# A post-norm decoder block on one core: value products of the attention laid out in column groups of 32, denominators spread by one more matmul

## The chip, the cores and the metric

The kernel runs on one core of one Trainium2 chip. The metric is the device time of one execution in microseconds (us), lower is better. TensorE multiplies matrices, VectorE and ScalarE work element by element, GpSimd (POOL in the profile) helps VectorE, and SyncE (SP) issues the transfers.

## The reference

Four sequences (B = 4) of 512 tokens with 128 channels pass through one block: a selective state-space scan with 16 states, cross-attention to 154 context rows with 16 heads of 8 channels, and a mixture of 8 experts of which 2 are used for a token. After each of the three a residual is added and a layernorm taken. Cut to what matters here:

```python
def _L0_xattn_ref(x, cond, q_w, q_b, kv_w, kv_b, proj_w, proj_b):
    q = (x @ q_w + q_b).reshape(B, N, H, hd).transpose(0, 2, 1, 3)      # H = 16, hd = 8
    kv = (cond @ kv_w + kv_b).reshape(B, condN, 2, H, hd)               # condN = 154
    k = kv[:, :, 0].transpose(0, 2, 1, 3)
    v = kv[:, :, 1].transpose(0, 2, 1, 3)
    attn = jax.nn.softmax(jnp.einsum('bhnd,bhmd->bhnm', q * scale, k), axis=-1)
    out = jnp.einsum('bhnm,bhmd->bhnd', attn, v)
    return out.transpose(0, 2, 1, 3).reshape(B, N, C) @ proj_w + proj_b
x = _layernorm(x + _L0_attn_ref(x, ...))        # the scan
x = _layernorm(x + _L0_xattn_ref(x, ctx_768, ...))
x = _layernorm(x + _L0_ffn_ref(x, ...))         # the experts
```

## The kernel before

Activations lie with channels on the 128 partitions and the 512 tokens of one sequence (a batch) in the free dimension. The work of one batch is cut into three stages, and the batches are pipelined over them: in one **step** the engines do the scan of batch p (stage 1, with the small projections of stage 0), the attention of batch b = p - 1 (stage 2) and the experts of batch c = b - 1 (stage 3). `run_steps` (L336) writes out five kinds of step: step 0 has a scan only, step 1 scan and attention, steps 2 and 3 (a hardware loop over c) all three, step 4 attention and experts, step 5 experts only. In the trace they end at about 102, 209, 331, 452, 538 and 576 us.

The order inside a step is not found by the engines. `plan()` (L73) gives every task a due time, and each engine's queue is its own tasks sorted by that time (`PLAN`, L179). An engine does its queue in order, and semaphores only make it wait. So a task that waits holds everything behind it on its engine.

**The attention of a batch.** Scores are formed twice. Tasks "mx" (L819) form them with tokens on the partitions, 3 heads to a PSUM bank, for VectorE to take the maxima; "mt" turns the maxima, which go by DMA as extra rows into the query tile `qs`. Tasks "st" (L840) then form the scores again with context rows on the partitions, the maximum subtracted by the added rows, in bf16 parts, into the one bank psS2. ScalarE's "p" (L529) writes their exponential to one of three buffers `pt`. Task "pv" (L862) multiplies them, in fp32, by the values. There are 20 items of st, p and pv for a batch (`ST_ITEMS`, L39): for each group r of 4 heads first one item for the last 26 context rows of the 4 heads (s = 0; its four st products are 32 columns wide and lie in four quadrants), then one item for each head's first 128 rows. PE's order is st(i+1), pv(i), st(i+2), pv(i+1), and so on. Since psS2 is one bank, st(i+1) waits for p(i).

**Value products before.** `vp` holds for each head a stationary tile of 128 columns that is zero but for 8 columns of values and 8 columns of ones, 64 columns further. All ten products of a half g (8 heads) add up in one bank psH[g]: rows 0 to 63 are the unnormalised outputs of 8 heads, rows 64 to 127 the denominators, each already repeated over the 8 channels of its head. `vr` is the same for the remaining context rows. Task "v" on VectorE (L659) fills both from PSUM, with 4 and 16 instructions. "rden" on ScalarE (L538) turns the denominators into reciprocals with Ln and Exp(-x), 64 rows. "o" on VectorE (L694) multiplies rows 0 to 63 by them into half of `oT`. After the second half "proj" (L872) is one fp32 matmul with `p_w`, and "s2" (L698) adds the residual. Then "centre", "square", "var", "rstd" and "norm" of layernorm 1 follow in the next step, and the experts after them.

**The end of a step.** The last scan result leaves as "y" 3 (PE), "s1" (VectorE, L645), then layernorm 0 ("centre" 0, "square" 0, "var" 0, "rstd" 0, "norm" 0), which gives x1. The next step begins with "cur" (VectorE, L617, two copies: `dt` and `xcur` of the next batch), on which "u" (POOL, L429, `ub`) and "a_bar" (ScalarE) wait, and with "q" (PE, L816, then VectorE L678). The query is split into three bf16 parts ("first" and "second" on ScalarE, "rest" and "third" on POOL), stored to DRAM and loaded back spread over heads ("q_store", "q_stack", L392 to L399), and the next mx waits for these.

Two lines carry the value products and the projection:

```python
vals = vr[:, r * 128:(r + 1) * 128] if s == 0 else vp[:, (4 * r + s - 1) * 128:(4 * r + s) * 128]
mm(psH[g][:, :], vals, pt[:, i % 3, :], start=(k == 0), stop=(k == N_ST // 2 - 1)).then_inc(pv_mm, 1)
...
mm(psH[0][:, :], w("p_w"), oT[:, :], start=True, stop=True).then_inc(pj_mm, 1)
```

## Time and profile before

| | |
|---|---|
| three runs | 575.48, 576.11, 577.22 us; median 576.11 us |
| the profiled execution | 576.3 us from its first to its last instruction; no other time of it is listed |
| instructions | 4046 |
| busy time | PE 332.0 us, DVE 380.0, POOL 230.2, ACT 202.7 |
| mean granted TensorE clock | 0.753 of full speed |

How to read it: no engine is busy for the whole span, so the length comes from chains of waits between engines. A row of the timeline gives start, length, engine, line, operation, tiles and in brackets how long the engine had been idle and what released it. An fp32 matmul appears as two records (x2). The profile's 1.00 of the granted clock is 2.4 GHz, its 0.50 is 1.2 GHz.

### The profile page before, as it was taken

The numbers are of one execution on the slowest core, as the hardware profiler recorded it, in microseconds if no ns is written. First come the engines' busy times: TensorE is split into PE (matmuls) and PEld (weight loads), VectorE is DVE, ScalarE is ACT, GpSimd is POOL, SyncE is SP. The second block draws the span as 40 slices with busy tenths as digits, with TensorE's granted clock in tenths as the row PEclk, the third lists the DMA queues.
The fourth block names the chain that finished last, engine by engine and source line by source line (L and its number), as shares of the span: only waits on it lengthen the run. The fifth ranks groups of instructions, "written<-read, shape, count | busy, mean of one in ns | idle before, by whom it ended". The sixth has DMA issues, their size and how long they took to land.

```text
span 576.3 us, 4046 instructions
## 1 busy us (share of the span) xinstructions
PE 332.0 (58%) x960; PEld 130.7 (23%) x960; DVE 380.0 (66%) x586; ACT 202.7 (35%) x322; POOL 230.2 (40%) x159
## 2 busy tenths in 40 slices
PE   5420245105756855386666751956938718987785
PEld 0000001002312312243222220422313304432331
DVE  4799992908988766397989482898996415711222
ACT  3640042400225366021353572032533620465423
POOL 3486761801867644023496252063674100110000
PEclk9665575555588887596997966698879866999679
DMA  7643035230320623120211713022200110000000
GB/s 219 286 155 124 22 107 223 59 114 42 117 74 1 234 102 127 47 73 3 108 58 36 291 48 132 2 75 73 75 18 29 36 78 0 3 20 0 0 1 18
DMA packets 10561, 46.53 MB, mean 81 GB/s; under 512 B 2768, under 2 KB 4752, under 8 KB 6032
## 3 DMA queue, kind: packets, MB, share of 16 engines
q1 hardware_dynamic: 10544, 46.34, 21.7%
q8 instruction: 6, 0.10, 0.1%
q14 instruction: 11, 0.09, 0.1%
HBM read 42.76 MB, written 3.38 MB: 80 GB/s over the span
## 4 chain that ended last, share of the span: by engine, by line
PE 28%; DVE 25%; issue 23%; DMA 9%; POOL 8%; ACT 5%; SPq 1%; DVEq 1%; POOLq 0%; ACTq 0%
DVE hst L635 12%; DMA qs<-q_parts 6%; DVE bbar L630 5%; PE psM L902 5%; PE psU L889 4%; PE psS L831 3%; DVE hc L643 3%; POOL hpair L442 2%; PE psH L871 2%; DVE mx L685 2%; PE psU L871 2%; POOL ub L436 2%; PE psG L899 2%; POOL hpair L446 1%; PE psY L792 1%
## 5 line engine op out<-in xcount | busy, mean ns | idle before, releaser
L442 POOL TENSOR_TENSOR hpair<-hc 128x512 f32<-128x512 f32 x32 | 47.0, 1469 | 173.1 <-DVE hc L643 173.1
L436 POOL TENSOR_TENSOR ub<-bcb,xcur 128x512 f32<-128x512 f32 x64 | 99.7, 1574 | 39.1 <-DVE xcur L625 28.2
L635 DVE TENSOR_TENSOR_SCAN hst<-abar,bbar 128x512 f32<-128x512 f32 x64 | 109.2, 1706 | 0.2
L685 DVE TENSOR_REDUCE mx<-psS 128x3 f32<-128x462 f32 (+1 forms) x96 | 53.2, 580 | 62.8 <-PE psS L831 61.5
L831 PE MATMUL psS<-ks,qs 72*128 72x154 bf16 x256 | 39.9, 287 | 91.7 <-issue 39.8
L630 DVE SCALAR_TENSOR_TENSOR bbar<-abar,ub 128x512 f32<-128x512 f32 x64 | 84.6, 1322 | 8.1 <-ACT abar L504 5.9
L533 ACT ACTIVATE pt<-psS 128x512 f32<-128x512 f32 x80 | 47.6, 595 | 82.8 <-PE psS L860 45.0
L792 PE MATMUL psY<-hpair,W 128*128 128x512 f32 x32 | 26.2, 913 | 73.7 <-POOL hpair L446 73.7
L643 DVE SCALAR_TENSOR_TENSOR hc<-hst,rA,bcb 128x512 f32<-128x512 f32 x64 | 58.5, 914 | 0.1
L831 PEld LDWEIGHTS psS<-ks,qs 72*128 72x128 bf16 x256 | 24.9, 118 | 134.0 <-issue 89.3
L563 ACT ACTIVATE gl<-psU,W 128x512 f32<-128x512 f32 x32 | 22.0, 686 | 91.1 <-PE psU L889 90.9
L889 PE MATMUL psU<-x,W 128*128 128x512 f32 x64 | 45.7, 804 | 1.7 <-ACT gl L563 1.5
L504 ACT ACTIVATE abar<-dt,W 128x512 f32<-128x512 f32 x64 | 43.4, 713 | 7.2 <-DVE xcur L625 4.0
L902 PE MATMUL psM<-gl,W 128*128 128x512 f32 x64 | 40.9, 726 | 0.0
L871 PE MATMUL psU<-pt,vp 128*128 128x512 f32 x64 | 36.5, 656 | 0.0
L871 PE MATMUL psH<-pt,vp 128*128 128x512 f32 x64 | 36.2, 659 | 0.0
L446 POOL TENSOR_TENSOR hpair<-hpair 128x512 f32<-128x512 f32 x16 | 34.3, 2141 | 1.3
L455 POOL TENSOR_TENSOR bcf<-bcf,nmp 8x512 f32<-8x512 f32 x8 | 12.2, 1521 | 50.3 <-ACT nmp L524 50.3
L860 PE MATMUL psS<-qs,ks 99*128 99x512 bf16 x64 | 27.1, 423 | 8.4 <-ACT pt L533 8.4
L750 DVE TENSOR_TENSOR gl<-gl,psG 128x512 f32<-128x512 f32 x32 | 21.8, 681 | 15.2 <-PE psG L899 15.2
L792 PEld LDWEIGHTS psY<-hpair,W 128*128 128x128 f32 x32 | 6.8, 257 | 84.9 <-POOL hpair L446 74.9
L524 ACT CAST nmp<-bcf 8x512 bf16<-8x512 f32 x8 | 4.9, 613 | 42.3 <-DVE bcf L693 42.3
(133 smaller groups left out, 440.4 us busy)
## 6 DMA issues: line engine op xcount, KB each, us to landing
bcb<-bc_rows SPq DMA_DIRECT2D x32, 1024.0 KB, 4.9
qs<-q_parts SPq DMA_DIRECT2D x12, 384.0 KB
q_parts<-qp SPq DMA_DIRECT2D x12, 128.0 KB, 1.7
ks<-k_parts SPq DMA_DIRECT2D x4, 360.0 KB
W<-in_pack SPq DMA_DIRECT2D x1, 1417.5 KB, 10.0
out_T<-dtall SPq DMA_DIRECT2D x4, 256.0 KB, 2.0
xall<-in_xT SPq DMA_DIRECT2D x1, 768.0 KB, 6.9
k_parts<-kpall SPq DMA_DIRECT2D x4, 120.0 KB, 2.0
```

The lines of the kernel that those rows point to most:

```text
L436: pool.tensor_tensor(ub[:, i % 4, :], bcb[:, k % N_BC, r, :], xcur[:, :], ALU.mult).then_inc(u_done, 1)
L442: pool.tensor_tensor(hpair[:, i % 2, :], hc[:, 2 * i % 4, :], hc[:, (2 * i + 1) % 4, :], ALU.add).then_inc(pair_done, 1)
L504: nc.scalar.activation(abar[:, i % N_ABAR, :], dt[:, :], ACT.Exp, scale=w("A", at=i, n=1)).then_inc(a_done, 1)
L533: nc.scalar.activation(pt[:, i % 3, :], psS[2][:, :], ACT.Exp).then_inc(p_done, 1)
L630: nc.vector.scalar_tensor_tensor(out=bbar[:, i % 2, :], in0=abar[:, i % N_ABAR, :], scalar=-1.0, in1=ub[:, i % 4, :], op0=ALU.add, op1=ALU ...
L635: nc.vector.tensor_tensor_scan(hst[:, i % 2, :], abar[:, i % N_ABAR, :], bbar[:, i % 2, :], 0.0, ALU.mult, ALU.add).then_inc(h_done, 1)
L643: nc.vector.scalar_tensor_tensor(out=hc[:, i % 4, :], in0=hst[:, i % 2, :], scalar=rA[:, i:i + 1], in1=bcb[:, k % N_BC, 2 + r, :], op0=ALU ...
L685: nc.vector.tensor_reduce(mx[:, tile, h0:h1], psS[i % 2][:, 0:(h1 - h0) * MC].rearrange("p (h m) -> p h m", m=MC), AX.X, ALU.max).then_inc ...
L831: last = mm(psS[i % 2][:, (h - h0) * MC:(h - h0 + 1) * MC], qs[0:9 * HD, h, tile * 128:(tile + 1) * 128], ks[0:9 * HD, h, 0:MC], start=Tru ...
L871: mm(psH[g][:, :], vals, pt[:, i % 3, :], start=(k == 0), stop=(k == N_ST // 2 - 1)).then_inc(pv_mm, 1)
L889: mm(psU[:, :], w("e_win", at=i * D, n=D), x2[:, :], start=True, stop=True).then_inc(up_mm, 1)
L902: mm(psM[:, :], w("e_wout", at=i * D, n=D), gl[:, i % N_GL, :], start=False, stop=(i == E - 1)).then_inc(dn_mm, 1)
```

## The change

The values of a head are no longer in a tile of 128 columns but in one of 32. Heads i and i + 4 of a half share the column group of 32 (j = head number modulo 4): channels at columns 0 to 7 or 8 to 15, ones in a single column, 16 or 17. A product for a head's 128 context rows writes 32 partitions of psH[g]; the products for the remaining rows keep 128 columns. The denominators now lie in two rows of each group, so ScalarE first copies the bank to SBUF (`oraw`), a new matmul with a constant 0/1 matrix `den_of` spreads them over the rows of their head in the same bank, and then Ln, Exp and the product follow, on 128 rows in place of 64. The outputs of 16 heads now lie over two tiles of 128 rows, and the projection is two matmuls with `pw`, the rows of `p_w` in the new order with zeros between, loaded by sixteen small transfers in step 0. "v" has 4 + 8 instructions in place of 4 + 16.

```diff
+    add(1, 50, "sp", "pw")
...
     for g, at in ((0, ST_AT + ST_STEP * 10 + 1.5 + O_LAG), (1, end)):
-        add(2, at, "act", "rden", g)
-        add(2, at + 1, "dve", "o", g)
-    add(2, end + 1.5, "pe", "proj")
-    add(2, end + 2.5, "dve", "s2")
+        add(2, at, "act", "oraw", g)
+        add(2, at + 0.6, "pe", "den", g)
+        add(2, at + 1.2, "act", "rden", g)
+        add(2, at + 2.2, "dve", "o", g)
+    add(2, end + 2.7, "pe", "proj")
+    add(2, end + 3.7, "dve", "s2")
...
-        vp = sb("vp", [128, HEADS * 128 + 64])
-        vr = sb("vr", [128, 4 * 128 + 64])
+        vp = sb("vp", [128, 2, 2, 4, 32])
+        vr = sb("vr", [128, 2, 2, 128])
...
-        rden = sb("rden", [64, 2, L])
-        oT = sb("oT", [128, L])
+        pw = sb("pw", [128, 2, D])
+        den_of = sb("den_of", [128, 4, 32])
+        oraw = sb("oraw", [128, 2, L])
+        rden = sb("rden", [128, 2, L])
+        oT = sb("oT", [128, 2, L])
...
+                    if t == "pw":
+                            for g in range(2):
+                                for k in range(2):
+                                    for j in range(4):
+                                        at = 64 * g + 32 * k + 8 * j
+                                        sp.dma_start(pw[32 * j + HD * k:32 * j + HD * (k + 1), g, :],
+                                                     wpack[at:at + HD, p0:p0 + D]).then_inc(pw_loaded, 16)
...
+                    elif t == "oraw":
+
+                        act.wait_ge(pv_mm, nth(b, (i + 1) * N_ST // 2 - 1, N_ST))
+                        nc.scalar.copy(oraw[:, i, :], psH[i][:, :]).then_inc(oraw_done, 1)
                     elif t == "rden":
 
-                        act.wait_ge(pv_mm, nth(b, (i + 1) * N_ST // 2 - 1, N_ST))
-                        nc.scalar.activation(rden[:, i, :], psH[i][64:128, :], ACT.Ln).then_inc(lden_done, 1)
+                        act.wait_ge(den_mm, nth(b, i, 2))
+                        nc.scalar.activation(rden[:, i, :], psH[i][:, :], ACT.Ln).then_inc(lden_done, 1)
...
-            nc.vector.memset(vr[:, :], 0.0).then_inc(zeroed, 1)
-            nc.vector.memset(vp[:, :], 0.0).then_inc(zeroed, 1)
+            nc.vector.memset(pw[:, :, :].rearrange("p g d -> p (g d)"), 0.0).then_inc(pw_zeroed, 1)
+            nc.vector.memset(vr[:, :, :, :].rearrange("p g i c -> p (g i c)"), 0.0).then_inc(zeroed, 1)
+            nc.vector.memset(vp[:, :, :, :, :].rearrange("p g i j c -> p (g i j c)"), 0.0).then_inc(zeroed, 1)
...
-                        nc.vector.tensor_tensor(oT[64 * i:64 * i + 64, :], psH[i][0:64, :], rden[:, i, :],
-                                                ALU.mult).then_inc(o_done, 1)
+                        nc.vector.tensor_tensor(oT[:, i, :], oraw[:, i, :], rden[:, i, :], ALU.mult).then_inc(o_done, 1)
...
-                        vals = vr[:, r * 128:(r + 1) * 128] if s == 0 else vp[:, (4 * r + s - 1) * 128:(4 * r + s) * 128]
-                        mm(psH[g][:, :], vals, pt[:, i % 3, :], start=(k == 0), stop=(k == N_ST // 2 - 1)).then_inc(pv_mm, 1)
+                        if s == 0:
+                            mm(psH[g][:, :], vr[:, g, r % 2, :], pt[:, i % 3, :], start=(k == 0), stop=False).then_inc(pv_mm, 1)
+                        else:
+
+                            mm(psH[g][32 * (s - 1):32 * s, :], vp[:, g, r % 2, s - 1, :], pt[:, i % 3, :],
+                               start=False, stop=(r % 2 == 1)).then_inc(pv_mm, 1)
+                    elif t == "den":
+                        if i == 0:
+                            pe.wait_ge(den_set, 3)
+                        pe.wait_ge(oraw_done, nth(b, i, 2))
+                        mm(psH[i][:, :], den_of[:, :, :].rearrange("p j c -> p (j c)"), oraw[:, i, :], start=True, stop=True).then_inc(den_mm, 1)
                     elif t == "proj":
                         pe.wait_ge(o_done, nth(b, 1, 2))
-                        mm(psH[0][:, :], w("p_w"), oT[:, :], start=True, stop=True).then_inc(pj_mm, 1)
+                        if isinstance(b, int) and b == 0:
+                            pe.wait_ge(pw_loaded, 16 * 16)
+                        mm(psH[0][:, :], pw[:, 0, :], oT[:, 0, :], start=True, stop=False)
+                        mm(psH[0][:, :], pw[:, 1, :], oT[:, 1, :], start=False, stop=True).then_inc(pj_mm, 1)
```

Three places show how the queues move. First **PE at the end of step 1**, which ends steps 2 and 3 alike; before (psY is "y" 3, psS "centre" and "var" 0, psH the projection):

```order
L860 MATMUL psS<-qs,ks 128x512
L871 MATMUL psU<-pt,vp 128x512
L792 MATMUL psY<-hpair,W 128x512
L871 MATMUL psU<-pt,vp 128x512
L797 MATMUL psS<-s,W 128x512
L802 MATMUL psS<-rstd,mean_w 128x512
L874 MATMUL psH<-oT,W 128x512
```

and now:

```order
L877 MATMUL psS<-qs,ks 128x512
L891 MATMUL psU<-pt,vp 32x512
L809 MATMUL psY<-hpair,W 128x512
L891 MATMUL psU<-pt,vp 32x512
L814 MATMUL psS<-s,W 128x512
L897 MATMUL psU<-oraw,den_of 128x512
L819 MATMUL psS<-rstd,mean_w 128x512
L902 MATMUL psH<-oT,pw 128x512
L903 MATMUL psH<-oT,pw 128x512
```

The products that add up values write 32 rows; the spreading matmul stands between "centre" 0 and "var" 0, and the projection is two.

Second **VectorE at the same place**; before:

```order
L648 SCALAR_TENSOR_TENSOR s<-xcur,onepD,psY 128x512
L696 TENSOR_TENSOR oT<-psU,rden 64x512
L700 TENSOR_TENSOR s<-psH,res 128x512
L655 TENSOR_TENSOR x<-psS,rstd 128x512
```

and now:

```order
L665 SCALAR_TENSOR_TENSOR s<-xcur,onepD,psY 128x512
L714 TENSOR_TENSOR oT<-oraw,rden 128x512
L672 TENSOR_TENSOR x<-psS,rstd 128x512
L717 TENSOR_TENSOR s<-psH,res 128x512
```

"norm" 0 (x<-psS) now stands ahead of "s2" (s<-psH). Behind both, in the next step, come the two copies of "cur".

Third **ScalarE in step 4**, around the middle of the attention; now:

```order
L562 COPY oraw<-psH 128x512
L554 ACTIVATE pt<-psS 128x512
L566 ACTIVATE rden<-psH 128x512
L568 ACTIVATE rden<-rden 128x512
L554 ACTIVATE pt<-psS 128x512 x8
L562 COPY oraw<-psU 128x512
L566 ACTIVATE rden<-psU 128x512
L568 ACTIVATE rden<-rden 128x512
```

Before, both rden instructions of the first half stood where the copy stands, ahead of p(11); now they stand behind p(11) and ahead of p(12), and wait for the spreading matmul.

## Rows read from the trace of the kernel before

**Rows 1.** The page: span, and engines' shares of the chain of waits.

```profile
span 576.3 us, 4046 instructions
...
PE 28%; DVE 25%; issue 23%; DMA 9%; POOL 8%; ACT 5%; SPq 1%; DVEq 1%; POOLq 0%; ACTq 0%
```

**Rows 2.** The chain of waits early in step 2: start us, us, what.

```profile
213.58 1.97 POOL zlog L455
...
220.62 17.77 DMA qs<-q_parts
```

**Rows 3.** Timeline at the end of step 1.

```profile
201.16 1.12 PE L792 MATMUL psY<-hpair,W 128*128 128x512 f32 x2 [1.97 <-POOL hpair L446]
...
203.13 1.12 PE L797 MATMUL psS<-s,W 128*128 128x512 f32 x2
...
206.07 1.02 PE L874 MATMUL psH<-oT,W 128*128 128x512 f32 x2
...
207.13 0.69 DVE L700 TENSOR_TENSOR s<-psH,res 128x512 f32<-128x512 f32 x1 [1.98 <-PE psH L874]
...
207.74 0.68 DVE L655 TENSOR_TENSOR x<-psS,rstd 128x512 f32<-128x512 f32 x1
...
209.36 4.16 POOL L436 TENSOR_TENSOR ub<-bcb,xcur 128x512 f32<-128x512 f32 x3 [8.26 <-DVE xcur L625]
```

**Rows 4.** Timeline of ScalarE and of PE in step 4, middle and end of the attention.

```profile
518.48 0.60 ACT L533 ACTIVATE pt<-psS 128x512 f32<-128x512 f32 x1
...
529.23 0.59 ACT L541 ACTIVATE rden<-psU 64x512 f32<-64x512 f32 x1 [1.22 <-PE psU L871]
529.85 0.63 ACT L543 ACTIVATE rden<-rden 64x512 f32<-64x512 f32 x1
```

```profile
519.13 0.39 PE L860 MATMUL psS<-qs,ks 99*128 99x512 bf16 x1 [0.65 <-ACT pt L533]
...
531.25 1.12 PE L874 MATMUL psH<-oT,W 128*128 128x512 f32 x2 [2.06 <-DVE oT L696]
```

**Rows 5.** PE's timeline in step 4, second half: the pitch of the items.

```profile
520.22 0.38 PE L860 MATMUL psS<-qs,ks 99*128 99x512 bf16 x1
...
521.30 0.38 PE L860 MATMUL psS<-qs,ks 99*128 99x512 bf16 x1
...
522.47 0.40 PE L856 MATMUL psS<-qs,ks 99*32 99x512 bf16 x4
...
523.76 0.38 PE L860 MATMUL psS<-qs,ks 99*128 99x512 bf16 x1
```

**Rows 6.** VectorE beside POOL in step 1; VectorE's L743, ns min/median/max.

```profile
188.82 1.71 POOL L436 TENSOR_TENSOR ub<-bcb,xcur 128x512 f32<-128x512 f32 x1
...
189.33 0.67 DVE L696 TENSOR_TENSOR oT<-psH,rden 64x512 f32<-64x512 f32 x1
...
189.93 1.69 DVE L635 TENSOR_TENSOR_SCAN hst<-abar,bbar 128x512 f32<-128x512 f32 x1
```

```profile
L743 DVE TENSOR_TENSOR z<-z,ws x4: 679/952/1225, 226.5 to 547.0; 8x512 f32<-8x512 f32 x4
```

**Rows 7.** Timelines of "v" and the next mx in step 2, and of SP in step 0.

```profile
224.84 1.62 DVE L675 TENSOR_TENSOR vr<-psH,W 26x8 f32<-26x8 f32 x16
...
239.20 0.64 DVE L685 TENSOR_REDUCE mx<-psS 128x3 f32<-128x462 f32 x1 [11.48 <-PE psS L831]
```

```profile
54.88 0.33 SPq L373 DMA_DIRECT2D bcb<-bc_rows  x1
80.79 0.34 SPq L367 DMA_DIRECT2D bc_rows<-bcf  x1
```

**Rows 8.** PE's timeline in step 0: an fp32 matmul with 32 columns.

```profile
25.78 1.91 PE L784 MATMUL psS<-xall,W 128*32 128x512 f32 x2
```

**Rows 9.** Busy time by windows: us, PE (x) PEld DVE ACT POOL, PEclk, DMA share, GB/s.

```profile
24.00:28.00 4.00, 4.00 (x5) 0.74 (x6) 4.00 (x5) 2.02 (x4) 0.61 (x1) 0.50 0.17 72
28.00:32.00 4.00, 2.30 (x4) 0.29 (x2) 4.00 (x4) 1.90 (x3) 3.72 (x2) 0.92 0.69 269
```

**Rows 10.** The chain of waits in step 1: one value product at 1.2 GHz.

```profile
154.11 1.71 PE psH L871 x2
```

More of the change, by code:

```diff
@@ L364, in walk @@
                 for t, i, batch, before in step_tasks("sp", p, b, c):
-                    if t == "bc":
+                    if t == "pw":
+                        if isinstance(p, int) and p == 0:
+                            p0 = cols["p_w"][0]
+                            sp.wait_ge(pw_zeroed, 1)
+                            for g in range(2):
[4 more added lines that the diff above has]
+                                                     wpack[at:at + HD, p0:p0 + D]).then_inc(pw_loaded, 16)
+                    elif t == "bc":
                         sp.wait_ge(bcf_done, nth(i))
@@ L420, in _ @@
             pool.wait_ge(w1_loaded, 16)
+            eye = ident.rearrange("p (j c) -> p j c", c=32)
+            for c0, n, i in ((0, HD, 0), (HD, HD, 1), (2 * HD, 2 * HD, 0)):
+                at = 2 * HD + i
+                pool.tensor_copy(den_of[:, :, c0:c0 + n], eye[:, :, at:at + 1].to_broadcast([128, 4, n])).then_inc(den_set, 1)
             pool.tensor_copy(sel[:, :, :], w("eye3", 96).unsqueeze(2).to_broadcast([96, E, 128])).then_inc(sel_set, 1)
@@ L664, in walk @@
                         for g in range(2):
-                            for n, i0 in ((7, 0), (1, 7)):
-                                at = g * 64 + i0 * HD
-                                nc.vector.tensor_tensor(every_136(vp, everything, g * 1024 + i0 * 136, n),
-                                                        heads(psH[0][:, at:at + n * HD]),
-                                                        heads(w("v_b", at=at, n=n * HD)), ALU.add)
+                            for i in range(2):
+                                at = (2 * g + i) * 4 * HD
+                                nc.vector.tensor_tensor(vp[:, g, i, :, i * HD:(i + 1) * HD], heads(psH[0][:, at:at + 4 * HD]),
+                                                        heads(w("v_b", at=at, n=4 * HD)), ALU.add)
                         for j in range(4):
                             rows = slice(32 * j, 32 * j + MREM)
-                            for r in range(4):
-                                o, at = r * 128 + (r % 2) * 32 + j * HD, (4 * r + j) * HD
-                                v0 = cols["v_b"][0] + at
-                                last = nc.vector.tensor_tensor(vr[rows, o:o + HD], psH[0][rows, 128 + at:128 + at + HD],
-                                                               W[rows, v0:v0 + HD], ALU.add)
+                            v0 = cols["v_b"][0]
+                            for i in range(2):
+                                at = (4 * i + j) * HD
+                                last = nc.vector.tensor_tensor(
+                                    vr[rows, :, i, 32 * j + i * HD:32 * j + (i + 1) * HD],
+                                    psH[0][rows, 128:256].rearrange("p (g c) -> p g c", g=2)[:, :, at:at + HD],
+                                    W[rows, v0:v0 + D].rearrange("p (g c) -> p g c", g=2)[:, :, at:at + HD], ALU.add)
                         last.then_inc(v_done, 1)
@@ L843, in walk @@
                         if i == 0:
-                            pe.wait_ge(ones_set, 17)
+                            pe.wait_ge(ones_set, 11)
                             if c is not None:
```

20 lines of the change are left out of this document (7 added, 13 removed).

## The prediction

> **What bounds the kernel now.** I read the page first [rows 1]: no engine holds more than 28% of the chain of waits, so a microsecond counts only where a chain passes. Then the chain itself, in order of time. It goes through the same places in each step: the end of a step (last scan result, layernorm 0), POOL's first three `ub` of the next batch, then the split of the query that stands behind them in POOL's queue, then 17.77 us of transfer `qs<-q_parts`, in which the engines run out of work [rows 2]. The transfer cannot start before the split is done, so **whatever delays the start of a step delays the whole step**. The windows, and the timelines around the two ends of the attention, show which of the changed tasks stand there.
>
> **Parts that cost nothing.** "v" on VectorE loses 8 of its 20 instructions. 16 of them take 1.62 us, 0.10 each [rows 7], so 0.8 us a batch. The next instruction that needs VectorE is a maximum, which comes after 11.48 us of idle time, released by PE, which waits for the transfer [rows 7]. I take 0; if that cover were gone it would be a gain of 0.8 us in each of four batches. The sixteen transfers of `pw` take some 0.34 us of SP each, 5.4 us, between two issues at 54.88 and 80.79 where SP has nothing else [rows 7]; 64 KB are lost among the loads of that time. If they landed in SP's busy stretch, they would cost up to 5.4 us. The clears of the set-up are shorter and `den_of` is three small copies on POOL; the first results of that stage come from ScalarE and from a transfer, which hide both. Taken as 0. The narrower weight loads are already drawn ahead of their matmuls: one item follows the other at 521.30 - 520.22 = 1.08 us [rows 5], and this is also p's 0.60 us [rows 4] plus st's 0.38 us [rows 5] plus two hand-overs of 0.05. Even a faster pv would not shorten it.
>
> **Do narrow matmuls stream faster?** The fp32 matmul with 32 columns takes 1.91 us for its two records at 1.2 GHz [rows 8], one value product with 128 columns takes 1.71 us on the chain at the same clock [rows 10]. So no: it is the 512 moving columns that count, and a gain is excluded.
>
> **1. The end of steps 1, 2 and 3.** In the trace "centre" 0 starts at 203.13 [rows 3]. The new copy (0.60, as p [rows 4]) is done by about 203.8, so the spreading matmul goes right behind "centre" 0, from 204.1 to 205.1. Ln and Exp follow (0.59 + 0.63 with 0.04 between [rows 4]), to 206.4, the product (0.69) to 207.1. "var" 0 is hardly later, because "square" 0 now comes ahead of Ln and Exp on ScalarE. The projection cannot start before 207.15. One matmul after a wait takes 1.12 us [rows 4], the second adds its streaming, which is what pv adds to an item, 1.08 - 0.22 = 0.86 (0.22: st's 512 columns in bf16, a quarter of 0.86). So "s2" starts at 209.15, where it started at 207.13 [rows 3]: **2.0 us later**. VectorE's two copies of "cur" stand behind it. "norm" 0, 0.6 us from its start to that of the next, is now already out of the way [rows 3], so `xcur` and POOL's three `ub` (until 213.52 [rows 3]) come 1.4 us later, and the split at 213.58 [rows 2] with them. The other arm ("s2", "centre" 1, "q", and the first part of the query behind layernorm 1 on ScalarE) arrives with it, since it is 2.0 later and had about 0.6 in hand. Step 4 has no new batch and no `ub`: there q itself is 2.0 later. Sum: 1.4 + 1.4 + 2.0 = **4.8 us**.
>
> **2. The end of the attention in step 4.** No scan runs beside it, and every task waits for the one before. Before: pv's end, Ln at 529.23, Exp, product, projection at 531.25 [rows 4]. Added: the copy 0.60 + 0.04, the spreading matmul 1.12 + 0.04, the second matmul of the projection 0.86: **2.7 us**, all on the path to the end.
>
> **3. The middle of the attention in step 4.** p(11) runs at 518.48, st(12) starts at 519.13 after 0.65 us of idle PE [rows 4]. Now p(11) is about 0.6 earlier and the spreading matmul takes the idle time, so st(12) stays. But p(12) now stands behind Ln and Exp, which wait for that matmul: p(12) would start at 519.56 and now starts at about 520.6. **1.05 us.** In steps 1 to 3 the same delay falls where PE waits for other work, 0.
>
> **4. Changing the width on PE.** A value product with 32 columns between two 128-column matmuls is new, and the trace has one of its kind: the four narrow score products (L856) between value products of 128 columns. From 521.30 to 523.76 two items take 2.46 us, in place of 2 x 1.08 = 2.16 [rows 5]: **0.30 us for a change to 32 columns and back**. The bounds: 0, if the narrow group costs this for other reasons, and 0.52, if both neighbours have to end before the next begins (0.38 - 0.22 and 1.02 - 0.86 from [rows 3, 5], and two weight loads of 0.1 uncovered). I take 0.30, the nearest row. The Trainium skill, page TensorEngine Tiling (Array Packing), section Key Properties, says that changing the tiling mode drains TensorE; by that rule alone the whole 0.52 would be due, and the sum 2.3 us larger. How many of these are new and on the path: in step 4 about four ahead of the item that waits for the maxima (1.2), three and a bit after it (1.0), in step 3 one ahead of the layernorm (0.3), and at the three ends of a step the last pv stands between "y" 3 and "centre" 0 (0.2 each, as "centre" also waits for "s1"). Sum **3.1 us**. The second halves of steps 1 to 3 have four or five each, but PE idles there for 1.97 us before "y" 3 [rows 3], which covers them.
>
> **5. The first product "o" of steps 1 to 3.** It read psH and took 0.67 us although POOL's `ub` ran from 188.82 to 190.53; the scan behind it, with both operands in SBUF, could not get on until POOL was done, 1.69 us in place of 1.2 [rows 6]. Now "o" has both operands in SBUF too. L743, of that kind, takes 679 ns alone and 1225 beside POOL [rows 6]. So "o" waits for 190.53, and the scan follows a whole product later, 0.6 us, on the path to "y" 3. Bounds 0 and 1.0 (a wait of a whole POOL instruction less what the scan waited already). The Trainium skill, page SBUF — State Buffer, section Who interferes with whom, has that rule: a VectorE instruction with two SBUF inputs contends with a GpSimd one that reads SBUF. By it the term stands; without it the sum would be 1.8 us smaller. 3 x 0.6 = **1.8 us**.
>
> **Sum:** 4.8 + 2.7 + 1.05 + 3.1 + 1.8 = 13.4 us, on the span of 576.3 [rows 1]: 589.7. The span is 0.2 us over the median of the runs, 576.1, so I predict **589.5 us**, 2.3% slower. With both unknown prices at their low ends it is 576.3 + 8.5, 584.6 after the 0.2; at their high ends (3.1 x 0.52 / 0.30 = 5.4, and 3.0) 593.0.
>
> **Rivals.**
>
> A. *Width changes and the port are free* (lower ends). For it: L856 is also four matmuls. 584.6 us. 12%.
>
> B. *The clock falls.* PE is granted 1.2 GHz in the attention's second halves, where it had 2.4, because its work is narrower and more broken up. Then a value product takes 1.71 us in place of 0.86 [rows 10] and an item twice 1.08; ten items after the middle of step 4 alone make +10.7, and the halves in steps 1 to 3 overrun their 2 us of slack: 600 to 615. Against it: before 28 us PE ran one 64-row matmul, then the 32-column one and a 64-column one, and the clock rose from 0.50 to 0.92 in the next window [rows 8, 9]. 10%.
>
> C. *The start of a step has more slack than I see*, and only step 4 pays: 2.7 + 1.05 + 2.2 = 5.9, so 582.0. For it: other waits in a step could absorb a delay. Against: `ub` is released by `xcur` and the split follows in 0.06 us [rows 2, 3]. 8%.
>
> D. *VectorE is what counts* (it has the most busy time), and eight fewer instructions a batch pay, while the added waits lie beside other work: 4 x 0.8 = 3.2 us, 572.9, **faster**. It decides for itself once "v" has no idle VectorE behind it. Against: 11.48 us of idle time [rows 7], and the end of step 4 has nothing beside it. 4%.
>
> **How the numbers follow.** The forecast has 66%. A measurement of this kernel can tell about 0.3% (1.7 us) from no change; the forecast, A, B and C are all slower than that. D splits between faster and no change, with a little for unforeseen shifts of the clock: faster 3%, same 3%, slower 94%. The range must leave out at most 2 in 10: 582 takes in C's value, 597 the high ends (593) and a clock that is lost for a part of a half. Outside remain most of B and D.
>
> **What would show it.** Right: "s2" starts about 2 us later after "y" 3 in steps 1 to 3, POOL's first `ub` 1.4 later; about 2.7 us more from the last pv to the projection's end in step 4; items at 1.38 us instead of 1.08 wherever a narrow pv stands between wide matmuls; the first "o" at 1.2 us or more in steps 1 to 3 but not in step 4. Wrong: items still at 1.08 (A), value products of 1.7 us late in step 4 (B), the same start of the transfer in steps 2 to 4 counted from "y" 3 (C), "v" followed directly by other work (D).

## The result, and the profile after

| | before | changed |
|---|---|---|
| median of 4 runs | 576.66 us (575.48 to 578.15) | 587.47 us (585.81 to 592.53) |
| span of the profiled execution | 576.3 us | 586.0 us (its own time 587.84) |
| instructions | 4046 | 4085 |

The ratio is 1.0193, with a 95% interval of 1.0143 to 1.0243. The change is slower by 10.8 us in the medians and 9.7 in the spans. Forecast were 13.4 on the span. The page of the changed kernel, span and shares of the chain:

```profile
span 586.0 us, 4085 instructions
...
PE 28%; DVE 26%; issue 23%; DMA 9%; POOL 8%; ACT 4%; SPq 1%; DVEq 1%; POOLq 0%; ACTq 0%
```

The shares are within a point of those before [rows 1]: the chain takes the same way and is longer. Its timeline at the end of step 1, where [rows 3] stood:

```profile
201.22 1.58 PE L809 MATMUL psY<-hpair,W 128*128 128x512 f32 x2 [2.61 <-POOL hpair L467]
202.73 1.92 PE L891 MATMUL psU<-pt,vp 128*32 128x512 f32 x2
204.57 1.40 PE L814 MATMUL psS<-s,W 128*128 128x512 f32 x2
204.68 0.59 ACT L562 COPY oraw<-psU 128x512 f32<-128x512 f32 x1 [6.41 <-PE psU L891]
205.81 1.02 PE L897 MATMUL psU<-oraw,den_of 128*128 128x512 f32 x2
206.87 0.60 ACT L566 ACTIVATE rden<-psU 128x512 f32<-128x512 f32 x1 [0.26 <-PE psU L897]
208.17 0.69 DVE L714 TENSOR_TENSOR oT<-oraw,rden 128x512 f32<-128x512 f32 x1 [4.58 <-ACT rden L568]
208.91 1.12 PE L902 MATMUL psH<-oT,pw 128*128 128x512 f32 x2 [1.12 <-DVE oT L714]
209.87 1.02 PE L903 MATMUL psH<-oT,pw 128*128 128x512 f32 x2
209.41 0.69 DVE L672 TENSOR_TENSOR x<-psS,rstd 128x512 f32<-128x512 f32 x1 [0.55 <-ACT rstd L534]
210.93 0.69 DVE L717 TENSOR_TENSOR s<-psH,res 128x512 f32<-128x512 f32 x1 [0.83 <-PE psH L903]
211.87 0.42 DVE L642 COPY xcur<-xall 128x512 f32 x1
212.56 4.17 POOL L457 TENSOR_TENSOR ub<-bcb,xcur 128x512 f32<-128x512 f32 x3 [11.40 <-DVE xcur L642]
```

"y" 3 comes 0.06 us later than in [rows 3], "s2" 3.80. The chain copy, spreading matmul, reciprocal, product and two matmuls is complete in these rows. The sum had it at 2.0 us. Nearly all of the rest, 1.6 us, is the clock: the last value product takes 1.92 us where others take 1.04, and "centre" 0 takes 1.40 in place of 1.12. The same stretch by windows (us, PE (x) PEld DVE ACT POOL, PEclk, DMA share, GB/s):

```profile
198.00:202.00 4.00, 1.39 (x4) 0.30 (x2) 0.49 (x1) 0.27 (x1) 2.52 (x2) 0.97 0.98 393
202.00:206.00 4.00, 4.00 (x6) 1.06 (x6) 0.75 (x1) 0.59 (x1) 0.00 (x0) 0.60 0.46 163
206.00:210.00 4.00, 2.88 (x7) 0.92 (x7) 1.29 (x2) 3.65 (x6) 0.00 (x0) 1.00 0.12 50
```

PE, which idled for 2.61 us before "y" 3, is granted 0.60 of its full clock just there. The chain of waits then goes on as in [rows 2], 2.68 us later at the transfer:

```profile
216.79 1.97 POOL zlog L476
...
219.49 1.51 POOL qp L480
...
223.30 17.66 DMA qs<-q_parts
```

In step 4 the middle and the second half of the attention (PE, then ScalarE), where [rows 4, 5] stood:

```profile
526.33 0.38 PE L877 MATMUL psS<-qs,ks 99*128 99x512 bf16 x1
526.64 1.04 PE L891 MATMUL psU<-pt,vp 128*32 128x512 f32 x2
528.33 0.39 PE L877 MATMUL psS<-qs,ks 99*128 99x512 bf16 x1 [0.65 <-ACT pt L554]
...
529.63 0.39 PE L877 MATMUL psS<-qs,ks 99*128 99x512 bf16 x1
529.95 1.05 PE L891 MATMUL psU<-pt,vp 128*32 128x512 f32 x2
530.70 0.51 PE L873 MATMUL psS<-qs,ks 99*32 99x512 bf16 x4
530.94 1.02 PE L891 MATMUL psU<-pt,vp 128*32 128x512 f32 x2
531.91 0.39 PE L877 MATMUL psS<-qs,ks 99*128 99x512 bf16 x1
```

```profile
527.16 0.63 ACT L568 ACTIVATE rden<-rden 128x512 f32<-128x512 f32 x1
527.69 0.58 ACT L554 ACTIVATE pt<-psS 128x512 f32<-128x512 f32 x1
...
537.74 0.59 ACT L562 COPY oraw<-psU 128x512 f32<-128x512 f32 x1 [1.14 <-PE psU L891]
```

p(12) starts when Exp leaves ScalarE, at 527.69, and st(13) follows at 528.33. The items are 1.30 us apart (528.33 to 529.63), where they were 1.08. But over the four narrow score products, which now lie between narrow value products, two items take 531.91 - 529.63 = 2.28 us, less than the 2.46 of before [rows 5].

**Where the time went.** I cut the time at five events that both traces show: first scores of a batch (first mx), "y" 3, the Ln of the second half ("rden"), "s2", and the end. Each cell is the difference of two start times; steps 1, 2 and 3 are divided by strokes. The rows below "changed" are the experiments of the next section.

| kernel | first mx to "y" 3 | "y" 3 to Ln | Ln to "s2" | "s2" to next first mx | step 4: first mx to Ln | Ln to "s2" | "s2" to end | span |
|---|---|---|---|---|---|---|---|---|
| before | 71.3 / 84.0 / 83.9 | 2.02 / 2.02 / 2.02 | 3.95 | 31.5 / 31.0 / 26.8 | 53.0 | 3.19 | 43.9 | 576.3 |
| changed | 71.9 / 84.6 / 84.0 | 5.65 / 4.05 / 4.06 | 4.06 | 30.3 / 30.4 / 26.3 | 56.8 | 4.07 | 42.4 | 586.0 |
| a1_change | 71.9 / 84.3 / 84.5 | 5.66 / 4.06 / 4.06 | 4.06 | 29.9 / 30.3 / 26.3 | 56.9 | 4.06 | 42.5 | 585.2 |
| a0_change | 71.9 / 84.4 / 84.6 | 5.65 / 4.06 / 4.05 | 4.06 | 30.1 / 30.1 / 26.7 | 56.7 | 4.52 | 45.2 | 589.2 |
| e1_o_psum | 70.3 / 83.8 / 84.1 | 5.69 / 4.05 / 4.05 | 4.03 | 30.1 / 30.0 / 27.0 | 56.9 | 4.03 | 42.5 | 583.1 |
| e1b_o_psum | 71.3 / 83.9 / 85.0 | 4.05 / 4.05 / 4.05 | 4.03 | 29.9 / 30.1 / 26.5 | 56.8 | 4.02 | 42.5 | 583.3 |
| e2_wide | 71.0 / 84.5 / 84.5 | 5.31 / 3.99 / 3.98 | 4.06 | 29.8 / 30.3 / 26.9 | 55.0 | 5.86 | 45.0 | 587.4 |
| e9_wide_psum | 71.5 / 84.3 / 83.9 | 5.44 / 5.43 / 3.99 | 4.03 | 29.3 / 30.4 / 26.6 | 55.5 | 5.47 | 42.5 | 584.9 |
| e3_no_spread | 71.3 / 83.5 / 83.8 | 5.31 / 3.69 / 3.69 | 4.05 | 29.8 / 29.8 / 26.7 | 53.9 | 4.62 | 45.0 | 582.5 |
| e4_one_proj | 70.9 / 84.0 / 83.9 | 5.53 / 4.05 / 5.66 | 3.20 | 30.6 / 30.4 / 26.1 | 57.2 | 3.20 | 44.7 | 584.6 |
| e5_cur_first | 71.0 / 84.2 / 84.6 | 4.05 / 5.66 / 5.65 | 4.06 | 29.4 / 28.3 / 26.1 | 57.0 | 4.06 | 42.6 | 583.7 |
| e6_query_first | 71.0 / 84.0 / 84.5 | 5.66 / 4.05 / 4.06 | 4.06 | 27.4 / 27.1 / 25.4 | 57.1 | 4.06 | 42.6 | 576.3 |
| e7_q_first_psum | 70.2 / 83.4 / 84.0 | 4.05 / 4.05 / 4.05 | 4.03 | 27.8 / 27.1 / 25.1 | 56.9 | 4.03 | 42.6 | 571.9 |
| e8_before_q | 70.3 / 83.9 / 83.6 | 2.02 / 2.03 / 3.56 | 3.95 | 29.9 / 29.3 / 26.8 | 53.3 | 3.20 | 42.3 | 567.7 |

Unrounded, the change against before: -0.57 until the first mx of step 1, +1.32 in the scans, +7.70 from "y" 3 to Ln, +0.33 from Ln to "s2", -2.28 from "s2" to the next first mx, +3.81 and +0.88 in step 4's attention, -1.49 after it: 9.70 in all. "y" 3 to Ln is the column to look at. In the changed kernel and its variants it has two values, about 4.05 (3.69 in e3_no_spread) and 1.3 to 1.6 more, and an execution has the larger one in none to two of its three steps. The larger one is the clock at this place. It is not fixed by the kernel: e1_o_psum and e1b_o_psum are the same kernel, and in step 1 they take 5.69 and 4.05. But neither is it shown to be chance. All three profiles of the changed kernel have it at the end of step 1 and only there, after PE had idled for 2.61 to 2.66 us; before has none, and idled for 1.97 there. Since PE idles longer there with the change, a part of the 1.6 us may belong to it.

One more cut separates a term cleanly: from the start of the first "o" to "y" 3. It takes 11.83 to 11.85 us in each of the three steps of before, and 12.47 to 12.49 in each of the nine steps of the three profiles of the changed kernel. That is 0.65 us a step, 1.95 in all; the other ups and downs of the first column lie ahead of the product.

### The profile page after: what moved, and what is told of

Its sections match the earlier page's. It is cut to its first block, busy times and chain, and to the rows that moved or that the text cites. A ratio compares the mean times of both kernels' runs of the same rounds, so it can differ in the third digit from the quotient of the medians.

```text
span 586.0 us, 4085 instructions
## 1 busy us (share of the span) xinstructions
PE 349.2 (60%) x984; PEld 117.7 (20%) x984; DVE 378.2 (65%) x545; ACT 206.9 (35%) x330; POOL 231.0 (39%) x162
## 4 chain that ended last, share of the span: by engine, by line
PE 28%; DVE 26%; issue 23%; DMA 9%; POOL 8%; ACT 4%; SPq 1%; DVEq 1%; POOLq 0%; ACTq 0%
DVE hst L652 12%; DMA qs<-q_parts 6%; DVE bbar L647 5%; PE psM L931 5%; PE psU L918 4%; PE psS L848 3%; DVE hc L660 3%; POOL hpair L463 2%; DVE mx L703 2%; POOL ub L457 2%; PE psU L891 2%; PE psG L928 2%; PE psH L891 2%; POOL hpair L467 1%; DVE oT L714 1%
## 5 line engine op out<-in xcount | busy, mean ns | idle before, releaser
L652 DVE TENSOR_TENSOR_SCAN hst<-abar,bbar 128x512 f32<-128x512 f32 x64 | 113.9, 1779 | 0.2
L703 DVE TENSOR_REDUCE mx<-psS 128x3 f32<-128x462 f32 (+1 forms) x96 | 53.3, 580 | 60.6 <-PE psS L848 59.4
L647 DVE SCALAR_TENSOR_TENSOR bbar<-abar,ub 128x512 f32<-128x512 f32 x64 | 80.8, 1262 | 8.9 <-ACT abar L525 5.9
L660 DVE SCALAR_TENSOR_TENSOR hc<-hst,rA,bcb 128x512 f32<-128x512 f32 x64 | 55.3, 865 | 0.1
L891 PE MATMUL psH<-pt,vp 128*32 128x512 f32 x64 | 37.7, 708 | 0.0
L891 PE MATMUL psU<-pt,vp 128*32 128x512 f32 x64 | 36.7, 681 | 0.0
L476 POOL TENSOR_TENSOR bcf<-bcf,nmp 8x512 f32<-8x512 f32 x8 | 15.2, 1895 | 51.6 <-ACT nmp L545 51.6
L714 DVE TENSOR_TENSOR oT<-oraw,rden 128x512 f32<-128x512 f32 x8 | 8.7, 1089 | 32.7 <-ACT rden L568 32.7
```

What stands on the lines that cost most here:

```text
L647: nc.vector.scalar_tensor_tensor(out=bbar[:, i % 2, :], in0=abar[:, i % N_ABAR, :], scalar=-1.0, in1=ub[:, i % 4, :], op0=ALU.add, op1=ALU ...
L652: nc.vector.tensor_tensor_scan(hst[:, i % 2, :], abar[:, i % N_ABAR, :], bbar[:, i % 2, :], 0.0, ALU.mult, ALU.add).then_inc(h_done, 1)
L660: nc.vector.scalar_tensor_tensor(out=hc[:, i % 4, :], in0=hst[:, i % 2, :], scalar=rA[:, i:i + 1], in1=bcb[:, k % N_BC, 2 + r, :], op0=ALU ...
L703: nc.vector.tensor_reduce(mx[:, tile, h0:h1], psS[i % 2][:, 0:(h1 - h0) * MC].rearrange("p (h m) -> p h m", m=MC), AX.X, ALU.max).then_inc ...
L891: mm(psH[g][32 * (s - 1):32 * s, :], vp[:, g, r % 2, s - 1, :], pt[:, i % 3, :], start=False, stop=(r % 2 == 1)).then_inc(pv_mm, 1)
```

## The experiments

Each was compared with the kernel before on its own chip, in three groups: a0_change to e3_no_spread, e4_one_proj to e8_before_q, and a1_change to e7_q_first_psum. The ratios have "before" as 1.

**a0_change, a1_change: the changed kernel again**, as yardsticks.

> The changed kernel once more, on the chip of the next three kernels, so that each stands beside it. My theory (added instructions on the path, plus the width of the value products and the port of the first 'o') says 1.5% to 2.5% slower than before again. If the 10 us were an accident of the clock at the end of step 1 (where y 3 and the last pv ran at 1.2 GHz), this run would be some 2 us shorter and show y 3 of step 1 at 1.1 us.

> The changed kernel again, on the chip of the three kernels that follow, as their yardstick: 1.017 to 1.022 of the kernel before, as in the two earlier comparisons.

Measured: 590.49 us, ratio 1.0200 (1.0168 to 1.0232), and 586.70 us, 1.0172 (1.0135 to 1.0210). With the first comparison (1.0193) the change costs 1.7 to 2.0%. The 10 us were no accident of the clock: a0_change was not 2 us shorter, and its "y" 3 of step 1 took 1.47 us again where 1.1 would have shown the full clock (1.71 in a1_change).

**e1_o_psum, e1b_o_psum: the reciprocals back in PSUM**, so that "o" has one operand in SBUF (the same kernel twice).

```diff
-    nc.scalar.activation(rden[:, i, :], rden[:, i, :], ACT.Exp, scale=-1.0)
+    nc.scalar.activation(psH[i][:, :], rden[:, i, :], ACT.Exp, scale=-1.0)
-    nc.vector.tensor_tensor(oT[:, i, :], oraw[:, i, :], rden[:, i, :], ALU.mult)
+    nc.vector.tensor_tensor(oT[:, i, :], oraw[:, i, :], psH[i][:, :], ALU.mult)
```

> The second rden instruction writes its reciprocals back into the PSUM bank instead of SBUF, and 'o' reads them there, so that it has one SBUF operand instead of two. Nothing else moves. If the port shared with POOL is what makes the first 'o' 1.75 us long in steps 1 to 3, it takes 0.69 us there and y 3 of each step comes 0.5 us earlier (0.2 to 0.6): 1 to 1.5 us less than the changed kernel. Rival: the 1.75 us only move the wait to the scan behind it, which then takes longer by the same; the time stays within 0.3 us of the changed kernel.

> The reciprocals in PSUM again, since the first comparison left the size of the effect open. Theory (one long product in each of steps 1 to 3, 1.07 us of VectorE each, and nothing else of the edit in the time): 1.5 to 3.2 us below the changed kernel run beside it. Rival (the gain of 5.4 us of the first comparison is real, so the port costs more than the product's own length): 4.5 us or more below it.

Measured: 585.10 us, 1.0116 (1.0067 to 1.0166), and 584.24 us, 1.0110 (1.0071 to 1.0150); by the ratios 4.9 and 3.6 us below the changed kernel beside them. VectorE and POOL in step 1, first of the changed kernel, then of e1b_o_psum:

```profile
188.23 1.71 POOL L457 TENSOR_TENSOR ub<-bcb,xcur 128x512 f32<-128x512 f32 x1
188.74 1.75 DVE L714 TENSOR_TENSOR oT<-oraw,rden 128x512 f32<-128x512 f32 x1
190.41 1.49 DVE L652 TENSOR_TENSOR_SCAN hst<-abar,bbar 128x512 f32<-128x512 f32 x1
191.83 0.66 DVE L647 SCALAR_TENSOR_TENSOR bbar<-abar,ub 128x512 f32<-128x512 f32 x1
```

```profile
188.09 1.72 POOL L457 TENSOR_TENSOR ub<-bcb,xcur 128x512 f32<-128x512 f32 x1
188.59 0.67 DVE L714 TENSOR_TENSOR oT<-oraw,psH 128x512 f32<-128x512 f32 x1
189.19 1.69 DVE L652 TENSOR_TENSOR_SCAN hst<-abar,bbar 128x512 f32<-128x512 f32 x1
190.81 0.90 DVE L647 SCALAR_TENSOR_TENSOR bbar<-abar,ub 128x512 f32<-128x512 f32 x1
...
200.44 1.12 PE L809 MATMUL psY<-hpair,W 128*128 128x512 f32 x2 [1.32 <-POOL hpair L467]
```

The product takes 1.75 us beside POOL with two SBUF operands, 0.67 with one, as the rule of the Trainium skill has it (page SBUF — State Buffer, section Who interferes with whom). From its start to the next `bbar` it is 3.09 us against 2.22: of the 1.08 us the scan gave 0.2 back at once. From its start to "y" 3 it is 12.48 us (201.22 - 188.74) against 11.85 (200.44 - 188.59), and the same in the other steps: the two PSUM runs take 11.83 to 11.85 in all six, as before did. So the second SBUF operand costs 0.65 us a step, 1.95 in all, the 0.6 of the forecast. The larger gains in the times are not explained by it; in the second profile the clock fell at no step's end, in the first in step 1 (5.69), and how often it does so in the other runs their times don't tell. Each gain has an interval of about 3 us to either side. Together they leave out zero, and the 1.95 lies inside both, so what the times gain beyond it stays open.

**e2_wide: value products with 128 columns in the new layout.** Two buffers were made single and shared for room, with a wait of the copy for the other half's "o".

```diff
-    mm(psH[g][32 * (s - 1):32 * s, :], vp[:, g, r % 2, s - 1, :], pt[:, i % 3, :],
-       start=False, stop=(r % 2 == 1))
+    at = (2 * g + r % 2) * 512 + 128 * (s - 1)
+    mm(psH[g][:, :], vp[:, at:at + 128], pt[:, i % 3, :],
+       start=False, stop=(k == N_ST // 2 - 1))
```

> The new layout and the new tasks stay, but each value product again has a stationary tile of 128 columns, zero outside its group of 32, so that PE never changes its width for a value product. (oraw is one buffer instead of two and the reciprocals lie in oT, for lack of room.) If changing the width costs what the trace after shows (items of 1.30 us instead of 1.08), items are at 1.08 again, the attention of step 4 is 1 us shorter and the end of each step 0.1 to 0.2: 1 to 1.7 us less than the changed kernel. Rival 1: narrow products were cheaper elsewhere (two in adjacent groups that overlap), and the time grows by 0 to 0.5 us. Rival 2: width also decides the clock; then the granted clock of the attention changes and the time moves by several us.

**e9_wide_psum: e2_wide and e1_o_psum together.**

> Both edits together: the weights of 128 columns in the new layout, and the reciprocals in PSUM. What is left of the change is the serial chain at attention's end (copy, spreading matmul, one more projection matmul) and the new value products' preparation. Theory (width changes cost 0.22 us each where attention runs alone and little elsewhere): step 4 from the first scores to the last reciprocal takes 1.6 us less than in the changed kernel, and the time is 1.5 to 2 us below the run with the reciprocals in PSUM alone. Rival (the widths cost nothing in the time, since the run with them alone had the same median as the changed kernel): the same time as that run, within 0.7 us.

Measured: e2_wide 590.90 us, 1.0219 (1.0189 to 1.0250), not the 1 to 1.7 below a0_change that were expected; e9_wide_psum 587.83 us, 1.0178 (1.0138 to 1.0218), 3.6 us above e1b_o_psum, where both the theory (below it) and the rival (level with it) had it lower. Yet the traces show what the edit was to gain. PE in step 4 of e2_wide:

```profile
525.77 0.39 PE L884 MATMUL psS<-qs,ks 99*128 99x512 bf16 x1 [0.76 <-ACT pt L554]
526.00 1.02 PE L899 MATMUL psU<-pt,vp 128*128 128x512 f32 x2
526.86 0.38 PE L884 MATMUL psS<-qs,ks 99*128 99x512 bf16 x1
```

Items are 1.09 us apart, against 1.30 with narrow products, and step 4's attention takes 55.0 and 55.5 us to its Ln, against 56.8. Right behind this, from Ln to "s2", the same instructions take 5.86 and 5.47 us instead of 4.06. The projection in e9_wide_psum, PE:

```profile
538.98 2.07 PE L910 MATMUL psH<-oT,pw 128*128 128x512 f32 x2 [2.04 <-DVE oT L721]
540.84 1.56 PE L911 MATMUL psH<-oT,pw 128*128 128x512 f32 x2
```

and two of its windows:

```profile
532.00:536.00 4.00, 3.32 (x10) 1.13 (x9) 0.00 (x0) 1.78 (x3) 0.00 (x0) 1.00 0.01 4
536.00:540.00 4.00, 1.96 (x4) 0.62 (x4) 0.69 (x1) 2.48 (x3) 0.00 (x0) 0.81 0.00 0
```

The first matmul takes 2.07 us instead of 1.12, the lower level of the clock. So the 1.3 to 1.8 us gained were lost in the next six. e9_wide_psum also has two slow endings of a step where e1b_o_psum has none, 2.8 us more. Of the ten profiles with narrow products two lose some 0.5 us here (a0_change with 4.52, e3_no_spread with 4.62), and both wide ones lose 1.4 or more. Whether the wide products bring the fall about, two profiles don't settle. What they settle is that the widths cost time on PE, and that their removal isn't worth anything that these comparisons can see.

**e3_no_spread: without the copy and the spreading matmul.** The kernel leaves out the spreading of the denominators, and Abs stands in for Ln.

```diff
-        add(2, at, "act", "oraw", g)
-        add(2, at + 0.6, "pe", "den", g)
-    nc.scalar.activation(rden[:, i, :], psH[i][:, :], ACT.Ln)
+    nc.scalar.activation(rden[:, i, :], psH[i][:, :], ACT.Abs)
-    nc.vector.tensor_tensor(oT[:, i, :], oraw[:, i, :], rden[:, i, :], ALU.mult)
+    nc.vector.tensor_tensor(oT[:, i, :], psH[i][:, :], rden[:, i, :], ALU.mult)
```

> The copy oraw and the spreading matmul are left out in both halves; the first rden instruction takes the absolute value of the bank instead of Ln (same length), and 'o' reads the bank, so the denominators are not those of the reference. Left of the change are the second projection matmul, the width of the value products and the order of norm 0 and s2. If the serial chain explains the loss: 1.8 us less at the end of step 4, 0.9 less in its middle, and at the end of steps 1 to 3 s2 comes 1.2 to 1.8 us earlier after y 3, and with it the next step; and the first 'o' is 0.69 us again: in all 7 to 9 us less than the changed kernel, that is within 0.6% of before. Rival (the width of the value products carries the loss): at most 3 us less.

Measured: 581.64 us, 1.0047 (1.0022 to 1.0072), 8.9 us below a0_change, the largest gain of any one part. The last items and the end of step 4:

```profile
531.06 1.80 PE L889 MATMUL psU<-pt,vp 128*32 128x512 f32 x4
...
532.89 0.60 ACT L564 ACTIVATE rden<-psU 128x512 f32<-128x512 f32 x1 [1.14 <-PE psU L889]
...
534.93 1.12 PE L900 MATMUL psH<-oT,pw 128*128 128x512 f32 x2 [2.07 <-DVE oT L712]
```

Ln comes 1.83 us after the last value products start; in the changed kernel it is 539.54 - 535.90 = 3.64. That is 1.81 us, copy and matmul with their hand-overs. p(12) is free as well, and first mx to Ln is 53.9 us. At the end of steps 1 to 3 it wins 0.36 us each (3.69 against 4.05), where 1.2 to 1.8 were expected: there Ln now stands behind layernorm 0's square on ScalarE (square at 326.48, Ln at 326.97 in step 2). The product also reads PSUM here, so this kernel holds the gain of e1_o_psum too (11.83 to 11.84 us from "o" to "y" 3). Added up at these places it is 3 x 0.65, 3 x 0.36 and in step 4 2.4 us (2.9 without the 0.5 that the clock takes before "s2"): 5.4 to 5.9 us. That is half of what the change costs. The median says 8.9 (by the ratios' intervals 6.6 to 11), and no row shows where the rest comes from.

**e4_one_proj: one projection matmul.** It leaves out the first half's eight heads.

```diff
-    mm(psH[0][:, :], pw[:, 0, :], oT[:, 0, :], start=True, stop=False)
-    mm(psH[0][:, :], pw[:, 1, :], oT[:, 1, :], start=False, stop=True).then_inc(pj_mm, 1)
+    mm(psH[0][:, :], pw[:, 1, :], oT[:, 1, :], start=True, stop=True).then_inc(pj_mm, 1)
```

> The changed kernel with one projection matmul (the second group's alone): the product of the first group's eight heads with the projection's weights is left out, so the output lacks those heads. Theory (the end of attention is one serial chain: copy, spreading matmul, Ln, Exp, product, two projection matmuls, s2): in step 4, where nothing else is under way, s2 comes 0.86 to 0.96 us earlier after the last reciprocal; at the end of steps 1 to 3, where s2 began 0.83 us after the norm in front of it on VectorE, it gains 0.8 us or a little less each; in all about 3.3 us, 0.994 of the change run again. Rival (layernorm 0 stands behind the second projection matmul on VectorE and ScalarE, so steps 1 to 3 give nothing): 0.9 us in all, 0.998.

Measured: 586.72 us, 1.0209 (1.0172 to 1.0247). Ln to "s2" is 3.20 us in all four steps, 0.86 less, as expected. In the time nothing is seen, and the interval leaves out the 1.013 that was expected (1.0193 x 0.994). In this profile two of three steps have the slow ending, where the changed kernel has one, and "s2" to the end takes 44.7 us where it takes 42.4: 1.5 and 2.3 us, together as much as the edit gave. Whether shorter work at these places makes the clock fall more often, or it fell so by chance, is not shown.

**e5_cur_first: "cur" ahead of "s2" on VectorE.**

```diff
-    add(2, end + 3.7, "dve", "s2")
+    add(3, -2.5, "dve", "s2")
```

> The changed kernel, with s2 put behind the two copies of cur on VectorE at the start of the next step; nothing is left out. xcur comes 1.2 to 1.5 us earlier at the start of steps 2 and 3, s2 at most 0.2 us later. Theory of two arms (the query's parts wait both for GpSimd's three products behind xcur and for ScalarE, where the first cast stands behind layernorm 1, which starts from s2): the second arm ends within 0.7 us of the first, so the transfer of the parts starts at most 0.7 us earlier in each of two steps and the time falls by 0 to 1 us. Rival (GpSimd's products alone bind): 1.3 us in each of two steps, 2.6 us in all.

Measured: 587.45 us, 1.0202 (1.0172 to 1.0232). POOL in step 2:

```profile
331.55 3.72 POOL L457 TENSOR_TENSOR ub<-bcb,xcur 128x512 f32<-128x512 f32 x3 [9.93 <-DVE xcur L642]
337.04 1.16 POOL L476 TENSOR_TENSOR zlog<-qf,qp 128x512 f32<-128x512 f32 x1 [1.78 <-ACT qp L545]
```

POOL is now done with its `ub` early and idles for 1.78 us until ScalarE's first cast, which stands behind layernorm 1. That is the second arm. The transfer starts 0.9 us earlier after "y" 3 at the starts of steps 2 and 3 (once the 1.6 us of the clock are taken off), a little more than the 0.7 expected, because the split alone takes 1.16 us and not 1.98. The rival, POOL alone, is out.

**e6_query_first, e8_before_q: the query ahead at the start of a step**, in the changed kernel (with e5_cur_first's edit) and in the kernel before.

```diff
-    add(1, Q_AT, "pe", "q")
-    add(1, Q_AT + 1, "dve", "q")
-    parts(1, Q_AT + 1.6, "q", "pool")
+    add(2, -0.1, "pe", "q")
+    add(2, 0.9, "dve", "q")
+    for at, engine, name in ((0.9, "act", "first"), (-1.4, "pool", "rest"),
+                             (2.8, "act", "second"), (-1.2, "pool", "third")):
+        add(2, at, engine, name, "q")
```

> The changed kernel with s2 behind cur, and with the query ahead at the start of each step: its matmul ahead of layernorm 1's on TensorE, its first cast ahead of layernorm 1's square on ScalarE, and its two splits behind the first product of GpSimd instead of the third. Nothing is left out. Theory (the start of steps 2 to 4 is bound by the chain from x1 to the query's parts in DRAM, and all that the change made later at a step's end is passed on by it): the split starts 2 to 3 us earlier in each step, the first scores of steps 1 to 4 follow as much earlier, and the time falls by 7 to 10 us, below the kernel before or level with it. Rival (the scan's chain on VectorE and GpSimd is as late as the transfer, since bbar(1) now waits behind the splits): the y matmuls of steps 1 to 3 come no earlier, and the time falls by under 3 us.

> The kernel before with the query ahead in the same way (s2 left where it was). Theory: the split starts about 2 us earlier in each step, and the time falls by 5 to 8 us below the kernel before, 0.986 to 0.991 of it. Rival (the scan's chain takes over): under 3 us, 0.995 or more.

**e7_q_first_psum: e6_query_first with e1_o_psum's edit.**

> The changed kernel with cur and the query ahead, and with the reciprocals in PSUM: the best form of the change that the runs so far point to. Theory (the gains add): 2 to 3 us below the run with the query ahead alone (1.0042 of the kernel before), so 0.999 to 1.001 of the kernel before, and still 4 us or more above the kernel before with the query ahead (0.9928). Rival (the step's end is set by another chain once the query is early): no change from 1.0042.

Measured: e6_query_first 579.57 us, 1.0042 (1.0012 to 1.0073), 7 to 9 us below the change; e8_before_q 572.00 us, **0.9928** (0.9900 to 0.9955), faster than both kernels; e7_q_first_psum 576.81 us, 0.9988 (0.9958 to 1.0018). POOL and ScalarE at the start of e8_before_q's last attention:

```profile
446.17 1.15 POOL L456 TENSOR_TENSOR zlog<-qf,qp 128x512 f32<-128x512 f32 x1 [11.62 <-ACT qp L525]
449.06 0.60 ACT L529 CAST qp<-zlog 128x512 bf16<-128x512 f32 x1
449.74 1.15 POOL L460 TENSOR_TENSOR qp<-zlog,qp 128x512 bf16<-128x512 f32 x1 [2.42 <-ACT qp L529]
```

"s2" to the next first mx shrinks by 1.6 and 1.8 us in steps 1 and 2 and by nothing in step 3. These rows say why: the second cast is due behind layernorm 1's Ln and Exp, and POOL waits 2.42 us for it. The first mx of step 1 comes 4.1 us earlier. The gain is 4 us by the ratio, a little less than the 5 to 8 that were expected; the 8.6 of the spans come from a profile whose time is the second lowest of the six. The changed kernel gains 7 to 9 us by its edit, which also moves "s2". The change is not undone by it: 0.6% stays between e7_q_first_psum and e8_before_q.

## Why the prediction held, and where its terms missed

The direction and the cause held: the added serial work at the attention's end, passed on by the start of each step. The size came out a fifth lower, 10.8 us by the medians and not 13.4. One step was left out of the sum (the clock at two places), and one term was about twice too large. In the prediction's order:

1. **End of steps 1 to 3 (4.8 us).** "y" 3 to "s2" grew by 2.14 us in steps 2 and 3, forecast 2.0 and 0.2 for the last narrow product. It grew by 3.74 in step 1, where the clock gave 1.6 on top, which the sum didn't have. At the first issue of the transfer `qs<-q_parts`, counted from "y" 3, 2.68, 1.48 and 2.15 us are left of it, in step 1 1.05 without the clock (e1b_o_psum). Forecast were 1.6, 1.6 and 2.2. So the 0.6 in hand at the starts of steps 2 and 3 were 1.1 and 0.7, and the end of step 3 had none, as forecast: 17.22, 17.21 and 17.21 us in the three profiles of the changed kernel against 15.07. Together 4.7 us without the clock, against 4.8 and 0.6 of the widths. SP's issue for step 4, before and changed, where "y" 3 starts at 443.51 and 448.32:

```profile
458.58 2.24 SPq L399 DMA_DIRECT2D qs<-q_parts  x3
```

```profile
465.54 2.24 SPq L416 DMA_DIRECT2D qs<-q_parts  x3
```

2. **End of the attention in step 4 (2.7 us).** From the last Ln or copy to "s2": 3.19 us (table) became 543.61 - 537.74 = 5.87. Measured 2.68.
3. **p(12) behind Ln and Exp (1.05 us).** st(13) is 8.11 us later than before, st(12) 7.20: 0.91.
4. **Widths (3.1 us).** The step that failed is the price of a change taken from four narrow scores, and the count. One narrow product costs 0.22 us, not 0.30, and narrow scores beside narrow products give 0.18 back. In step 4 the first half lost 0.70 us (forecast 1.2) and the second 0.40 (1.0), the ends of steps some 0.14 each (0.2), and nothing is seen of the 0.3 in step 3: 1.5 in all. Against wide products in the same layout the price is 1.3 to 1.8 us. The rule of the Trainium skill (page TensorEngine Tiling (Array Packing), section Key Properties: a change of the tiling mode drains TensorE) agrees in kind, since items with a change are 1.30 us apart and those of e2_wide 1.09; at the 0.52 reckoned for a full wait of both neighbours the items would be 1.60 us apart, and they are 1.30.
5. **The first "o" (1.8 us).** It takes 1.75 us in steps 1 to 3 and 0.69 in step 4, and costs 0.65 us up to "y" 3 in each of the three: 1.95. This term was right in mechanism and size.
6. **Not in the sum.** -0.57 us until the first mx of step 1, and -1.49 after "s2" in step 4. The latter goes with the clock: a0_change, the same kernel, takes 45.2 us there and a1_change 42.5, where before took 43.9. Windows of before and of the changed kernel, 12 us behind that "s2" in each:

```profile
544.00:548.00 4.00, 4.00 (x9) 1.24 (x8) 0.68 (x1) 1.99 (x4) 0.00 (x0) 0.57 0.00 0
```

```profile
556.00:560.00 4.00, 2.85 (x7) 0.80 (x5) 0.89 (x2) 3.49 (x6) 0.00 (x0) 0.91 0.00 0
```

Before is granted 0.57 there and the changed kernel 0.91. The clock's +1.6 and -1.5 cancelled in this pair of profiles; that is luck. In the medians they need not, which may be a part of the 1.1 us between 10.8 and 9.7. Without the clock the places add up to 4.7 at the steps' ends, 1.95 for the product and 4.7 in step 4 (3.81 + 0.88), 11.3 us. The three comparisons of the changed kernel say 9.9 to 11.6.

**The parts taken as nothing** stayed so: in the three profiles of the changed kernel the first mx of step 1 came no later, and "s2" to the next first mx never grew. **The rivals:** A is out (items at 1.30 us, "o" at 1.75). B's mechanism is out, as the value products of step 4 take 1.02 to 1.05 us a pair of records to the end; the clock did matter, but at the ends of steps. C is out: the starts of steps 2 and 3 had 1.1 and 0.7 us in hand instead of 0.6, but the transfer starts later in all three. D is out: the transfer still ends last, and VectorE idles for 10.86 us ahead of the first maxima of step 2 (11.48 before).

## What to carry to other kernels

Ask of an edit first where its added instructions stand in a serial chain: leaving out a copy, one matmul of 1 us and the longer product gave back 8.9 of some 11 us here by the medians (5.4 to 5.9 at the places that the rows show), while cutting VectorE's instructions from 586 to 545, where it idled anyway, gave nothing that could be seen. If a step is bound by its start, the order of the queues there is worth more than the arithmetic: the query ahead of a layernorm and of two products gave 4 us to the kernel before and 8 to the changed one, where "s2" was moved as well. Before a part of a microsecond is believed, cut both traces at the same events, and look at the granted clock of each piece.
